# Two attention stages of a four-layer block: sums of exponentials as a product with ones, one tile per slot, and heads in pairs

## What was changed

Layer 1: two heads (`pair1`) are one job of five phases. Their score products, one from partitions 0 to 63 and one from 64 to 127, alternate, and each head's 1024 scores go to one pair of adjacent banks (`wide`), made from the experts' four banks; the maximum and the exponential each take all 1024 in one instruction. Products with the values alternate between the two heads as well. Turned parts lie in `p_ring` and exponentials in the experts' H buffers. The keys and the first tokens are placed earlier, and a tile follows every two slots.

Layer 2: the job `cosine` has ten phases and a tile starts in every slot. Exponentials are turned and multiplied by the values without division; 16 more products per tile, with a small matrix of ones and zeros, leave each head's sum beside its output. VectorE takes the reciprocal of 128x256 sums and multiplies once. The row `bo2` is added to the query ahead of the output.

```diff
@@ -209,25 +209,29 @@
 
     def middle(b, at):
 
-        weights("a1", at - 4, at)
-        weights("a1k", at - 4, at)
-        ctx1 = small(Job("context1", 4, b=b), at + 2)
-        s = at + 2
+        weights("a1", at - 10, at - 6)
+        weights("a1k", at - 10, at - 6)
+        ctx1 = small(Job("context1", 4, b=b), at - 8)
+        tiles = list(range(b * TPB, (b + 1) * TPB))
         for i, c in enumerate(chunks_of(b)):
-            s = tokens(2, c, at + 2 + 3 * i, ("llg", "llb"), True)
-        s = max(s, ctx1)
-        for i in range(TPB):
-            e = small(Job("keys1", 3, tile=b * TPB + i, b=b), s + i)
-        s, e = s + 1, e
-        for i in range(TPB):
-            t = b * TPB + i
-            q = s + 5 * i
-            small(Job("query1", 4, tile=t, b=b), q + 2)
-            h0 = max(e, q + 6)
-            for h in range(4):
-                end = small(Job("head1", 4, tile=t, h=h, b=b), h0 + (h * 5) // 4)
-            end = small(Job("out1", 2, tile=t, b=b), end)
-            s = h0 - 6 - 5 * i
+            s = max(ctx1, tokens(2, c, at - 6 + 8 * i, ("llg", "llb"), True))
+            for k, t in enumerate(tiles_of(c)):
+                e = small(Job("keys1", 3, tile=t, b=b), s + k)
+            if i == 0:
+                for k in range(2):
+                    small(Job("query1", 4, tile=tiles[k], b=b), s + 4 + k)
+        for i, t in enumerate(tiles):
+            at0 = e + 2 * i
+            if i > 1:
+                small(Job("query1", 4, tile=t, b=b), at0 - 5)
+            for h in range(2):
+                job = Job("pair1", 5, tile=t, h=h, b=b)
+                put(at0 + h, 0.2, job, 0)
+                put(at0 + h, 0.4, job, 1)
+                put(at0 + h + 1, 0.1, job, 2)
+                put(at0 + h + 1, 0.3, job, 3)
+                put(at0 + h + 1, 0.5, job, 4)
+            end = small(Job("out1", 2, tile=t, b=b), at0 + 2)
...
-        s = attention(2, b, e, 3)
-        small(Job("context3", 4, b=b), s)
-        for i, c in enumerate(chunks_of(b)):
-            e = tokens(5, c, s + i)
+        s = tokens(4, 2 * b, s)
+        tokens(4, 2 * b + 1, s)
+        for i, t in enumerate(tiles):
+            job = Job("cosine", 10, layer=2, tile=t, b=b)
+            for p, (late, rank) in enumerate(((0, 0.4), (1, 0.5), (2, 0.2), (3, 0.1), (3, 0.3), (4, 0.6), (5, 0.05), (5, 0.55),
+                                              (6, 0.8), (7, 0.75))):
+                put(s + i + late, rank, job, p)
+            if i % CT == CT - 1:
+                e = tokens(5, t // CT, s + i + 8)
+        small(Job("context3", 4, b=b), s + 9)
...
-        banks = [ctx.enter_context(nc.psum_tensor(f"bank{i}", [P, BANK], F32)) for i in range(8)]
+        wide = [ctx.enter_context(nc.psum_tensor(f"wide{i}", [P, 2 * BANK], F32)) for i in range(2)]
+        banks = ([w[:, i * BANK:(i + 1) * BANK] for w in wide for i in range(2)]
+                 + [ctx.enter_context(nc.psum_tensor(f"bank{i}", [P, BANK], F32)) for i in range(4, 8)])
...
+                elif kind == "cosine":
+                    if p == 0:
+                        query(j, D)
+                    elif p == 1:
+                        e.wait_ge(*j.q_at)
+                        wait_free(j.ps2)
+                        for i in range(2):
+                            m = turn(j.ps2.it[:, i * P:(i + 1) * P], j.q[:, i * P:(i + 1) * P])
+                        m.then_inc(j.turned[0], 1)
+                    elif p == 2:
+                        e.wait_ge(*j.qT_at)
+                        for t in j.kv:
+                            e.wait_ge(*t)
+                        for i in range(2):
+                            for t in j.wide_free[i]:
+                                e.wait_ge(*t)
+                            for r in range(2):
+                                m = e.matmul(wide[i][:, r * BANK:r * BANK + 4 * KC], j.qT.it[64 * r:64 * r + 64, i * P:(i + 1) * P],
+                                             KT2[64 * r:64 * r + 64, i, :, :].rearrange("p h k -> p (h k)"), start=True, stop=True)
+                            m.then_inc(j.scored[i][0], 1)
+                    elif p in (3, 4):
+                        if p == 3:
+                            e.wait_ge(*j.exp[1])
+                        for g in (2 * p - 6, 2 * p - 5):
+                            wait_free(j.ps4[g])
+                            for h in range(4):
+                                m = turn(j.ps4[g].it[0:KC, h * P:(h + 1) * P], j.pb.it[:, (4 * g + h) * KC:(4 * g + h + 1) * KC])
+                            m.then_inc(j.p_turned[g][0], 1)
+                    elif p == 5:
+                        for t in j.pT_at:
+                            e.wait_ge(*t)
+                        e.wait_ge(*at["load"].ones2)
+                        wait_free(j.ops)
+                        pT = j.pT.it[3]
+                        for i in range(2):
+                            for values in (True, False):
+                                for two in range(2):
+                                    for q4 in range(4):
+                                        hh = 8 * i + 2 * q4 + two
+                                        c0 = i * P if values else D + i * P
+                                        m = e.matmul(j.ops.it[32 * q4:32 * q4 + 32, c0:c0 + P],
+                                                     V2[:, hh // 2, two, :] if values else ones2[:, two, :],
+                                                     pT[0:KC, hh * P:(hh + 1) * P], start=two == 0, stop=two == 1)
+                        m.then_inc(j.pv[0], 1)
+                    elif p == 7:
+                        project_out(j, j.w, KD * 256, 2)
...
-                elif kind == "head1":
-                    h, r, i = j.h, 64 * (j.h % 2), j.h // 2
+                elif kind == "pair1":
+                    c = j.h
                     if p == 0:
                         e.wait_ge(*j.q.qT_at)
                         e.wait_ge(*j.k1)
+                        for r in range(2):
+                            for t in j.wide_free[r]:
+                                e.wait_ge(*t)
                         for n in range(2):
-                            wait_free(j.ps[n])
-                            m = e.matmul(j.ps[n].it[:, :], j.q.qT.it[r:r + 64, i * P:(i + 1) * P],
-                                         KT1[r:r + 64, i, n * 512:(n + 1) * 512], start=True, stop=True)
-                            m.then_inc(j.scored[n][0], 1)
+                            for r in range(2):
+                                m = e.matmul(wide[r][:, n * BANK:(n + 1) * BANK], j.q.qT.it[64 * r:64 * r + 64, c * P:(c + 1) * P],
+                                             KT1[64 * r:64 * r + 64, c, n * 512:(n + 1) * 512], start=True, stop=True)
+                                if n == 1:
+                                    m.then_inc(j.scored[r][0], 1)
                     elif p == 2:
-                        e.wait_ge(*j.normal)
-                        for n in range(3):
-                            wait_free(j.ps4[n])
-                            kp = P if n < 2 else KC
-                            for a in range(4 if n < 2 else 1):
-                                c0 = n * 512 + a * P
-                                m = turn(j.ps4[n].it[0:kp, a * P:(a + 1) * P], j.pb.it[:, c0:c0 + kp])
-                            m.then_inc(j.p_turned[n][0], 1)
+                        e.wait_ge(*j.normal[0])
+                        e.wait_ge(*j.normal[1])
+                        wait_free(j.ps4[0])
+                        for r in range(2):
+                            h = 2 * c + r
+                            m = turn(j.ps4[0].it[0:KC, r * P:(r + 1) * P], j.q.sc.it[:, h * KC:(h + 1) * KC])
+                        m.then_inc(j.p_turned[0][0], 1)
+                        for r in range(2):
+                            wait_free(j.ps4[1 + r])
+                            for a in range(4):
+                                m = turn(j.ps4[1 + r].it[:, a * P:(a + 1) * P], j.pb[r].it[3][:, a * P:(a + 1) * P])
+                            m.then_inc(j.p_turned[1 + r][0], 1)
                     elif p == 3:
-                        if h == 0:
+                        for r in range(2):
+                            wait_free(j.ps4[3 + r])
+                            for a in range(4):
+                                m = turn(j.ps4[3 + r].it[:, a * P:(a + 1) * P], j.pb[r].it[3][:, 512 + a * P:512 + (a + 1) * P])
+                            m.then_inc(j.p_turned[3 + r][0], 1)
+                    elif p == 4:
+                        if c == 0:
                             wait_free(j.q.ops)
-                        for n in range(3):
-                            e.wait_ge(*j.pT_at[n])
-                            kp = P if n < 2 else KC
-                            for a in range(4 if n < 2 else 1):
-                                blk = 4 * n + a
```

(126 more changed lines are left out.)

344 lines of the change are left out of this document (148 added, 196 removed).

## The program it belongs to

```python
# layer 1: 4 heads of 64; keys are the 1024 tokens of the batch and 77 context rows
q, k, v = split_heads(q), split_heads(k), split_heads(v)
qn = rmsnorm(q, qn_g) * 64 ** -0.5
kn = rmsnorm(k, kn_g)
attn = softmax(where(full_mask, einsum('bhid,bhjd->bhij', qn, kn), -FLT_MAX))
out = einsum('bhij,bhjd->bhid', attn, v) @ Wo.T + bo

# layer 2: 16 heads of 16; keys are 77 context rows
Qp = query @ Wq + bq
Q, K = l2norm(Qp), l2norm(key @ Wk + bk)         # over the whole width of 256
attn = softmax(einsum('bhqd,bhkd->bhqk', Q, K) * 16 ** -0.5)
out = einsum('bhqk,bhkd->bhqd', attn, V) @ Wo + bo
x = layernorm(out + Qp) * ln_gamma + ln_beta
```

## The kernel as it stood

| what | value |
|---|---|
| time, median of three runs | 3441.84 us |
| time of the profiled execution | 3436.95 us |
| span of its profile | 3434.9 us |
| PE (TensorE matmul) busy | 3044.5 us, 89% |
| DVE (VectorE) busy | 1968.7 us, 57% |
| ACT (ScalarE) busy | 1346.4 us, 39% |
| POOL (GpSimd) busy | 186.2 us, 5% |
| chain that ended last, by engine | PE 68%, DVE 21%, ACT 5% |

### One profiled run, no edit

The page is one execution under the profiler, slowest core; times in us unless marked ns, Lnnn a source line. Parts: engine busy times, 40 slices in busy tenths (PEclk is TensorE's granted clock), DMA queues, the critical chain, the costliest instruction groups (busy, mean ns, idle before and its releaser), DMA issues.

```text
span 3434.9 us, 43876 instructions
## 1 busy us (share of the span) xinstructions
PE 3044.5 (89%) x16312; PEld 2498.9 (73%) x16312; DVE 1968.7 (57%) x4557; ACT 1346.4 (39%) x2358; POOL 186.2 (5%) x230
## 2 busy tenths in 40 slices
PE   5899997888777799999996987877899999989999
PEld 4798996565655688888884665655678787869998
DVE  5545445555555487777545555655578787444443
ACT  2475554333122243333443333032333333535554
POOL 1100000100013000000001000012000000000000
PEclk9799998888776999999997888767999999979999
DMA  2001111000100100100110000000101001001111
GB/s 79 19 32 44 50 44 42 1 1 1 35 7 22 61 32 31 44 25 31 44 42 1 1 1 16 25 6 24 62 31 44 25 31 43 19 31 50 50 50 38
DMA packets 33806, 105.83 MB, mean 31 GB/s; under 512 B 4220, under 2 KB 8931, under 8 KB 33213
## 3 DMA queue, kind: packets, MB, share of 16 engines
q1 hardware_dynamic: 33597, 103.02, 8.9%
HBM read 100.91 MB, written 2.10 MB: 30 GB/s over the span
## 4 chain that ended last, share of the span: by engine, by line
PE 68%; DVE 21%; ACT 5%; issue 4%; POOL 1%; DMA 0%; SPq 0%; DVEq 0%; ACTq 0%; POOLq 0%
PE bank L1034 14%; PE bank L1035 13%; PE bank L1036 13%; PE bank L1420 7%; PE bank L1049 6%; PE bank L1332 3%; PE bank L1352 3%; DVE P L2310 2%; PE bank L1505 2%; DVE MASK L2311 2%; DVE P L1801 1%; PE bank L1246 1%; DVE MASK L2317 1%; DVE P L2319 1%; PE bank L1385 1%
## 5 line engine op out<-in xcount | busy, mean ns | idle before, releaser
L1733 ACT ACTIVATE H_raw<-bank,cols 128x512 f32<-128x512 f32 x544 | 373.9, 689 | 809.9 <-PE bank L1036 809.2
L1420 PE MATMUL bank<-W_raw,H_raw 128*128 128x256 f32 x2176 | 523.7, 384 | 23.6 <-DVE X L2181 21.8
L1034 PE MATMUL bank<-XT_hi,W_hi 128*128 128x512 f32 x1088 | 479.0, 440 | 6.4 <-DVE W_lo L1930 2.9
L1420 PEld LDWEIGHTS bank<-W_raw,H_raw 128*128 128x128 f32 x2176 | 414.6, 192 | 92.1 <-issue 28.3
L1035 PE MATMUL bank<-XT_lo,W_hi 128*128 128x512 f32 x1088 | 431.5, 397 | 0.0
L1036 PE MATMUL bank<-XT_hi,W_lo 128*128 128x512 f32 x1088 | 429.2, 394 | 0.0
L1049 PE MATMUL bank<-ident,P 128*128 128x128 f32 (+1 forms) x1360 | 236.8, 326 | 169.3 <-DVE P L1801 101.9
L2174 DVE TENSOR_TENSOR H_lo<-H_raw,H_hi 128x512 fp32r<-128x512 f32 x272 | 187.9, 692 | 275.4 <-ACT H_hi L1736 273.9
L1049 PEld LDWEIGHTS bank<-ident,P 128*128 128x128 f32 (+1 forms) x1360 | 189.0, 172 | 212.7 <-DVE P L1801 111.7
L1034 PE MATMUL bank<-W_hi,H_hi 128*128 128x256 f32 x1088 | 308.4, 283 | 1.3 <-DVE X L2181 1.1
L1036 PE MATMUL bank<-W_hi,H_lo 128*128 128x256 f32 x1088 | 308.3, 283 | 0.0
(11 more groups left out here) (268 smaller groups left out, 5227.1 us busy)
## 6 DMA issues: line engine op xcount, KB each, us to landing
W_raw<-in_blocks SPq DMA_DIRECT2D x136, 512.0 KB, 3.3
V_raw<-in_blocks SPq DMA_DIRECT2D x37, 512.0 KB, 3.9
X<-in_x SPq DMA_DIRECT2D x4, 512.0 KB, 7.0
V_whole<-in_up_embed SPq DMA_DIRECT2D x2, 1024.0 KB, 5.5
out<-X SPq DMA_DIRECT2D x4, 512.0 KB, 2.9
P<-in_ctxw SPq DMA_DIRECT2D x5, 256.0 KB, 4.1
rows<-in_rows SPq DMA_DIRECT2D x1, 1024.0 KB, 5.1
P<-in_ctxw SPq DMA_DIRECT2D x5, 128.0 KB, 4.6
```

The lines of the kernel that those rows point to most:

```text
L1034: e.matmul(out, lh, rh, start=first, stop=False, skip_group_check=True)
L1420: m = e.matmul(out, raw[:, i * P:(i + 1) * P], j.wd[f // 4].hold.it[2][:, f % 4 * D:(f % 4 + 1) * D], start=f == 0 and i % 2 == 0, stop=f ...
L1733: e.activation(raw[:, :], j.ups[p].it[:, :], ACT.Gelu, bias=bias).then_inc(j.gelu[p][0], 1)
```

## Timing with the edit

New time over old: 0.9373, so faster.

The kernel after takes 3224.71 us (median of four runs, 3223.52 to 3226.42), the kernel before 3440.71 us on the same chip: a ratio of 0.9373, 95% interval 0.9361 to 0.9386.

A forecast was written before the change was run, and what follows sets the result against it. It took TensorE as the busiest engine in both stages, with waits dominating layer 2 and a VectorE loop limiting layer 1's gain. Gains of 77 + 45 + 15 = 137 us gave 3305 us, range 3235 to 3365.

The forecast's parts named there:

- layer 2's total: Layer 2: about 15 us a tile becomes about 12, a gain of 45 us over 16 tiles.
- layer 1's term: Layer 1's attention: a tile falls from 28.8 to 24 us, gaining 5 us x 16 tiles, about 77 us.
- The stage before takes 230 us, 28.8 us a tile: Layer 1's attention before the change: 230 us for one batch with PE busy 206.15, 28.8 us a tile.
- Neighbouring products of two heads overlap: Layer 1's scores and values: if pairs halve, TensorE falls by 8 us a tile, to about 18.
- 5 us of 8: Layer 1, per tile: TensorE's work falls by 8 us, but only 5 us is counted as gained time.
- TensorE is the busiest engine in layer 1: Both stages: TensorE is busiest; in layer 2, at a clock of 0.64, waits between phases cost more than work.
- A loop of VectorE's maxima, normalising and copies: Layer 1: this loop with the turns takes 10 us a pair, plus the query's work: 24 us a tile.
- At TensorE's pace: Layer 1: if pairs ran fully at TensorE's pace, the kernel would be near 3240 us.
- The rival that stretches a tile by 3 us: Pairs don't overlap; VectorE's longer slots and lower clock stretch a tile 3 us: about 3480 us; chance of slower 0.04.
- work hardly falls; but with a tile in every slot the waits overlap: Layer 2: the reason given for a tile falling from about 15 to about 12 us.
- the row of 0.66 us: Layer 2 profile row: 16 products of 128 columns over separate column groups took 0.66 us.
- An earlier start of keys and tokens gives 15 us: Starting layer 1's keys and tokens under the last expert gives perhaps 15 us.

## Review

### Why the prediction was wrong

It forecast 3305 us with 3235 as its lowest; the kernel took 3224.7. The direction was right, and layer 2's total was nearly right. The step that failed is layer 1's term. The prediction let a tile fall from 28.8 to 24 us and put the gain at 77 us. Measured, a tile fell from 31 to 20.7 us, and layer 1 gained 166 of the 212 us between the profiled spans. Its reason, two heads overlapping in the array, carries less than half of that.

The main cause of the outcome is in layer 1 and has two parts of about the same size. TensorE no longer stalls for one of three small PSUM banks and no longer runs at half speed behind each such stall (78 us when both stalls of a tile are taken out of the kernel before). And two heads' products overlap in the array (69 us). The rows that show it:

| kernel | layer 1, first and second stage, us | granted clock, first stage | time, us |
|---|---|---|---|
| before | 248.4, 246.3 | 0.86 | 3440.7 |
| before, heads' score banks apart from the small ones | 229.2, 229.6 | 0.90 | 3396.5 |
| before, query's bank apart as well | 211.8, 208.5 | 0.96 | 3364.7 |
| after, no overlap of two heads in the array | 196.4, 195.4 | 0.93 | 3293.4 |
| after, only the values' overlap undone | 179.2, 178.5 | 0.97 | 3256.7 |
| after, maximum and exponential in halves | 169.0, 169.6 | 0.93 | 3243.5 |
| after | 165.5, 163.3 | 0.92 | 3224.7 |

- **Small banks, 42 us by the move that the change makes, 78 us with the query's bank.** With nothing changed but the PSUM banks of the scores, taken from the experts' idle four, the kernel before took 3396.5 us in place of 3438.9 beside it. With the query's bank moved too it took 3364.7 in place of 3442.6. The change doesn't move the query's bank.
- **Two heads overlapping in the array, 69 us.** With that alone taken away, by order and one wait, the kernel after took 3293.4 us. The values' share is 32 us; the scores' was not measured by itself.
- **One instruction for 1024 scores in place of two, 19 us.** With maximum and exponential in halves the kernel after took 3243.5 us. In its profiled run, the fastest of the four, the two stages together are 10 us longer.

What the change does was thus measured at 42 + 69 + 19 = 130 of 166 us. The first was measured from the kernel before and the others from the kernel after, so they need not add up exactly. What holds the other 36 us was not isolated. Its size is close to the 32 us that the query's bank gave on top in the kernel before, and the kernel after has no stall for a small bank left: in its first stage TensorE waits for VectorE's copies of turned parts and for its normalising, and for nothing else. These are all the waits of its products there (us in total, times, longest):

```profile
PE bank L1413 <- DVE P L2167: 20.7, 15, 1.4
PE bank L1081 <- DVE H_whole L2161: 8.4, 6, 5.9
```

The heads of a tile now take ten small banks and not twenty, the query's work is placed earlier, and the phases stand in another order. Which of these took the second stall away is open.

Point by point:

- *The stage before takes 230 us, 28.8 us a tile.* Wrong. The window ended at 848 us, while the last values of the stage start at 866.6. The stage is 248.4 us, 31 a tile. Over 16 tiles this step hid 16 x 2.25 = 36 us of the gain.
- *Neighbouring products of two heads overlap and TensorE falls by 8 us a tile, to about 18.* Right as work: score and value products fell from 77.9 + 78.5 us of PE in the first stage to 38.2 + 41.0, and PE busy in the stage to 136.5 us, 17 a tile. Less is gained in time: this is 153 us of PE in two stages, and taking the overlap away cost 69 us. Without overlap PE is busy for 189.1 us of the first stage in place of 136.5, but idle for 6.9 in place of 29.5. The prediction expected such a discount too, 5 us of 8.
- *TensorE is the busiest engine in layer 1; waits cost more than work only in layer 2.* This left the small banks without a term. PE was busy for 90% of layer 1's stage, but at a clock of 0.86. Once a tile the turns waited 1.5 us for one of three small banks, which a head's scores and the query's product shared with them, and the next 8 us ran mostly at 1.2 GHz: four score instructions took 3.65 us in place of 1.95. The prediction read the clock of layer 2 as a sign of waits, and not that of layer 1. The new score banks stand in the diff and had no term in the sum.
- *A loop of VectorE's maxima, normalising and copies holds a pair to 10 us, and the query's work comes on top: 24 us a tile.* From first to last score product it is 154.8 us over 15 steps, or 10.3 us from pair to pair, and this has the query's work in it. So the query's work did not come on top, and a tile takes 20.7 us. What the loop would take without that work was not measured. The step was 16 x 3.3 = 53 us too dear. With the hidden 36 us it makes the 89 us that the term of 77 us lacked.
- *At TensorE's pace the kernel would be near 3240 us.* The sum doesn't give this. At 18 us a tile in place of 28.8 the prediction's own numbers make 16 x 10.8 = 173 us, with 45 and 15 a time near 3209 us. A range that reached as low would have held the measured time. The rival that stretches a tile by 3 us comes to some 3490 us, not 3480, if it gains nothing elsewhere.
- *Layer 2 gains 45 us.* Measured 49.5, right in size. The reason is borne out in small part only: "work hardly falls; but with a tile in every slot the waits overlap". A tile in every third slot gave back only 8 us. The division put back ahead of the turns, in place of the products with ones, gave back 21. In the kernel before all 8 tiles of a batch waited for it there, 16.5 us in all. That run put back both the place and the form of the division, so it doesn't tell them apart. The other 20 us or so stay open. PE busy did fall, from 101.3 to 78.5 us in the first batch, with the clock at 0.83 in place of 0.66. The reciprocal was estimated at 1.7 us and measured at 1.76. The products with ones cost 1.35 us of PE busy a tile, not 0.7: the row of 0.66 us that the 0.7 comes from holds 16 instructions, and a tile has 32.
- *An earlier start of keys and tokens gives 15 us.* It gave none: in the second batch, from the last expert product to the first score product, 63.6 us became 68.6. TensorE's timeline, before and after, shows the turns of the second chunk of tokens:

```profile
1851.77 1.97 PE L1049 MATMUL bank<-ident,P 128*128 128x128 f32 x8 [11.78 <-DVE P L1801]
```

```profile
1758.37 1.91 PE L1081 MATMUL bank<-ident,P 128*128 128x128 f32 x8
```

The last expert product starts at 1816.2 in the kernel before and at 1709.6 in the kernel after, so these turns moved from 35.6 to 48.8 us behind it. The first chunk's keys came earlier and stand ahead of the second chunk's normalisation in VectorE's order, and the scores need both. This was read from the traces; the old placement was not run by itself.

The Trainium skill, in "TensorEngine Tiling (Array Packing)", Key Properties, says that tiles of the array operate independently and can load and multiply in parallel. The trace agrees: four score instructions of two heads took 1.02 us against 1.95 of one. The same page, under PSUM Bottleneck, warns that the copy out of PSUM may become the bottleneck after a fourfold speed-up of TensorE. Here, with two kinds of products sped up twofold, the first stage goes the same way: TensorE's waits for copies of turned parts out of PSUM went from 9.0 us in the kernel before to 20.7 us in the kernel after.

### What to carry to other kernels

A stage with its busiest engine at 90% can still owe much to its waits, if the granted clock is below 1: read the clock of every stage and look for the short stall ahead of each slow stretch, then ask which buffer it waited for. When a diff moves a buffer into another ring, price the stalls of the old ring as a term of its own, slow stretch included. And measure a stage from the first to the last instruction of its own lines, not by a window chosen from the page.

### What the runs showed of the hardware

- Order alone did not part two heads' score products. They use partitions 0 to 63 and 64 to 127 and other banks; issued four of one head and then four of the other they took 1.99 us for eight, and only a wait between them made it 4.02. The Trainium skill, in "TensorE: Matmul & The Clock Gate", Part 3, tells of weight loads pulled ahead where the row groups differ; whether that is what happened here no row shows. Value products in two column groups did need to alternate: eighteen took 1.97 us one head after the other, sixteen took 1.04 alternated.
- Stalls of 1.5 and 2.1 us in a stage otherwise busy were each followed by products at about half speed, at a granted clock of 0.58 and 0.57 over some 8 us. Taking these stalls away raised the stage's clock from 0.86 to 0.96 and, together with the stalls themselves, shortened it by 36.6 us.
- Not every short stall did this. In the first stage of the kernel after TensorE waited up to 1.4 us for a copy 15 times, once in nearly every pair of heads, and of the 16 groups of eight score instructions eleven took 1.99 us and five 2.3 to 3.8. What decides it was not measured.
- With more work the clock was higher. With the value products of a pair one head after the other PE had 16 us more busy time in the stage, and the clock stood at 0.97 and not 0.92, while PE was busy for 85% of it in place of 82%.
